# Sums of squares without GpSimd, and one order for all steps of a fused local-attention kernel

### What is the reference?

```python
# x: (2, 1024, 128)
x = x + layernorm(linear_attention(layernorm(x)))   # cumulative sums of outer products, heads of 8
x = x + layernorm(stack(layernorm(x)))

def stack(x):                       # 6 layers, 16 heads of 64, window 32
    for i in range(6):
        x = attn_layer(shift_tokens(x), ...) + x
        x = ffn_layer(shift_tokens(x), ...) + x
    return x

def attn_layer(x, Wqkv, qs, ksc, Wo):
    q, k, v = split(x @ Wqkv)
    q = l2norm(q) * qs              # x / sqrt(sum of 64 squares), for each head
    k = l2norm(k) * ksc
    q, k = rotary(q), rotary(k)
    return local_attention(q, k, v) @ Wo   # softmax over this and the previous window

def ffn_layer(x, g, bln, W1, b1, W2, b2):
    a, gate = split((layernorm(x) * g + bln) @ W1 + b1)
    return a * gelu(gate) @ W2 + b2
```

### Which lines change?

GpSimd's folding is gone, and VectorE reduces all 64 squares of a head. The written-out first and last steps are gone, with their choice of tiles: one loop over 21 steps has a new order of calls on every engine, and leaves out what a step has no block for. The linear attention has a new order on every engine.

```diff
             def norm_square(n, k, use):
-                dve.wait_ge(S[f"{use}_folded"], 2 * (n + 1))
+                dve.wait_ge(S[f"{use}_squared"], 2 * (n + 1))
                 dve.tensor_reduce(ss[:, k * HEADS:(k + 1) * HEADS],
-                                  squares[:, k, :].rearrange("p (h d) -> p h d", h=HEADS)[:, :, 0:DH // 4],
+                                  squares[:, k, :].rearrange("p (h d) -> p h d", h=HEADS),
                                   AX.X, ALU.add).then_inc(S[f"{use}_summed"], 1)
```

ScalarE, end of the step, and VectorE around the maxima:

```diff
                 exp(m - 1, 0)
                 exp(m - 1, 1)
                 copy_probs(m - 1, 0)
-                copy_probs(m - 1, 1)
                 copy_v(m, 0)
-                # next step: stage(m), copy_v(m - 1, 1), log_squares(m - 1), find_roots(m - 1)
+                copy_probs(m - 1, 1)
+                copy_v(m, 1)
+                # next step: stage(m), log_squares(m - 1), find_roots(m - 1)
...
                 ff_polish(m - 2)
-                ff_norm(m - 2)
                 turn_cos(m, 0, "q", 0)
+                ff_norm(m - 2)
                 turn_sin(m, 0, "q", 0)
-                turn_cos(m, 0, "q", 1)
+                norm_square(m, 1, "k")
                 largest(m - 1, 0)
                 ff_gate(m - 2, 0)
+                ff_gate(m - 2, 1)
                 take_max(m - 1, 0)
                 largest(m - 1, 1)
-                ff_gate(m - 2, 1)
                 take_max(m - 1, 1)
+                turn_cos(m, 0, "q", 1)
                 ff_gate(m - 2, 2)
-                norm_square(m, 1, "k")
                 turn_sin(m, 0, "q", 1)
-                sums(m - 1)
-                invert(m - 1)
                 residual2(m - 2)
+                sums(m - 1)
                 norm_square(m, 0, "q")
-                weigh(m - 1, 0)
-                clamp(m)
-                weigh(m - 1, 1)
-                polish(m)
+                invert(m - 1)
+                # next step: clamp(m - 1), weigh(m - 2, 0), weigh(m - 2, 1), polish(m - 1)
```

GpSimd, linear attention (the other engines are put in order about it) and layers:

```diff
-            pool.wait_ge(w_loaded, 32)
+            clear_values(3)
             weigh_qv(0)
             multiply(0)
+            multiply(1)
             weigh_qv(1)
             weigh_qv(2)
-            multiply(1)
             weigh_qv(3)
...
-                tables(m)
-                add(m - 1, 0, "q", 0)
-                add(m - 1, 1, "k", 0)
-                add(m - 1, 1, "k", 1)
-                add(m - 1, 0, "q", 1)
-                scale(m - 1, 1, "k", 0)
-                scale(m - 1, 1, "k", 1)
-                scale(m - 1, 0, "q", 0)
-                scale(m - 1, 0, "q", 1)
-                fold(m, 1, "k")
-                fold(m, 0, "q")
+                tables(m)
+                scale(m - 1, 1, "k", 0)
+                scale(m - 1, 1, "k", 1)
+                scale(m - 1, 0, "q", 0)
+                scale(m - 1, 0, "q", 1)
+                add(m, 1, "k", 0)
+                add(m, 0, "q", 0)
+                add(m, 1, "k", 1)
+                add(m, 0, "q", 1)
```

On TensorE the linear attention now calls, after the projections:

```diff
             turn_queries(0)
             sum_outer(0)
-            turn_queries(1)
-            # the prefix: wait for qv_weighted, add_state(4 .. 7)
             sum_outer(1)
-            read_state(0)
+            add_prefix()
+            turn_queries(1)
+            add_block(1)
+            read_state(0)
```

More of the change, by code:

```diff
@@ L300, in project @@
             def project(i):
+                if i == 0:
+                    pe.wait_ge(w_loaded, 32)
                 pe.wait_ge(keysT_copied, i + 1)
@@ L338, in read_state, with add_prefix, add_block, turn_mixed @@
                 pe.matmul(ps_out, qT[:, f, :], state[:, f % 2, :], start=True, stop=True).then_inc(out_done, 1)
[L340 to L347, removed]
-            turn_queries(1)
[L349 to L352, removed]
-            read_state(0)
-            for f in range(1, FULL):
+            def add_prefix():
+                pe.wait_ge(qv_weighted, PARTS)
+                for s in range(FULL, LB):
+                    add_state(s, s == FULL, s == LB - 1)
+            def add_block(f):
                 pe.wait_ge(state_kept, f)
                 add_state(f - 1, False, True)
[L357 to L360, removed]
+            def turn_mixed(f):
                 pe.wait_ge(norm_m.done, f + 1)
@@ L365, in _ @@
                 pe.transpose(ps_turn[f % 2][:, 0:P], xm[:, f, :], ident).then_inc(x0T_done, 1)
+            turn_keys(0)
+            project(0)
+            turn_keys(1)
+            turn_keys(2)
+            project(1)
+            project(2)
+            turn_keys(3)
+            project(3)
+            turn_queries(0)
+            sum_outer(0)
+            sum_outer(1)
+            add_prefix()
+            turn_queries(1)
+            add_block(1)
+            read_state(0)
+            sum_outer(2)
+            add_block(2)
+            read_state(1)
+            sum_outer(3)
+            add_block(3)
+            read_state(2)
+            read_state(3)
+            turn_mixed(0)
+            turn_mixed(1)
+            turn_mixed(2)
         @block.scalar
@@ L427, in copy_x, with root_x, root_out, root_mixed @@
                    .then_inc(x0T_copied, 1)
+            def root_x(i):
+                norm_x.root(act, i)
+            def root_out(f):
+                norm_o.root(act, f)
+            def root_mixed(f):
+                norm_m.root(act, f)
+            def cast_tables():
+                act.wait_ge(weights.tables_loaded, 16 * weights.TABLES)
+                act.activation(kept.ident16[:, :], ident, ACT.Copy)
+                act.activation(kept.window16[:, :, :], weights.window[:, :, :], ACT.Copy)
             square_x(0)
-            norm_x.root(act, 0)
+            root_x(0)
             square_x(1)
-            norm_x.root(act, 1)
             copy_keys(0)
+            root_x(1)
             square_x(2)
-            norm_x.root(act, 2)
+            root_x(2)
+            square_qv(0)
+            square_x(3)
             copy_keys(1)
-            square_x(3)
-            norm_x.root(act, 3)
-            square_qv(0)
+            root_x(3)
+            root_qv(0)
             copy_keys(2)
-            root_qv(0)
             square_qv(1)
@@ L447, in _ @@
             square_qv(3)
+            copy_queries(0)
             root_qv(3)
[L449 to L463, removed]
+            square_out(0)
+            copy_queries(1)
+            cast_tables()
+            root_out(0)
+            square_out(1)
+            root_out(1)
+            square_mixed(0)
+            root_mixed(0)
+            square_mixed(1)
+            square_out(2)
+            root_mixed(1)
+            root_out(2)
+            scale_mixed(0)
+            square_out(3)
+            square_mixed(2)
+            root_out(3)
+            root_mixed(2)
+            copy_x(0)
+            scale_mixed(1)
+            scale_mixed(2)
+            copy_x(1)
+            copy_x(2)
         @block.vector
@@ L547, in _ @@
             sum_qv(2)
+            make_center()
+            sum_qv(3)
             scale_qv(2)
-            sum_qv(3)
             scale_qv(3)
[L551 to L562, removed]
+            weigh(0)
+            reduce(0)
+            weigh(1)
+            keep_state(0)
+            keep_state(1)
+            reduce(1)
+            add_out(0)
+            weigh(2)
+            add_out(1)
+            reduce(2)
+            keep_state(2)
+            scale_out(0)
+            scale_out(1)
+            weigh(3)
+            add_out(2)
+            keep_state(3)
+            reduce(3)
+            invert_mixed(0)
+            add_out(3)
+            scale_out(2)
+            invert_mixed(1)
+            scale_out(3)
+            invert_mixed(2)
         @block.gpsimd
@@ L574, in _, with clear_values @@
             pool.memset(kept.kT[:, :, :, :], 0.0)
-            for w in range(NW // 2):
+            def clear_values(w):
                 pool.memset(kept.vwin[:, :, w, :, :, :], 0.0)
             def weigh_qv(i):
+                if i == 0:
+                    pool.wait_ge(w_loaded, 32)
                 pool.wait_ge(qv_scaled, i + 1)
@@ L597, in mix @@
                 pool.tensor_tensor(x1[:, f, :], x[:, f, :], o[:, f, :], ALU.add)
-            pool.wait_ge(w_loaded, 32)
+            clear_values(3)
             weigh_qv(0)
             multiply(0)
+            multiply(1)
             weigh_qv(1)
             weigh_qv(2)
-            multiply(1)
             weigh_qv(3)
[L606 to L611, removed]
+            multiply(2)
+            multiply(3)
+            clear_values(2)
+            clear_values(0)
+            mix(0)
+            mix(1)
+            clear_values(1)
+            mix(2)
+            mix(3)
 def layers(nc, weights, kept, x1, x0T, xT, ident, mean_w, center_w, eps, out):
@@ L717, in layers @@
                    "attnT": (("attnT_copied", 2),)}
[L718 to L725, removed]
         held = {(use, n): k for use, _, k in USES for n in range(BLOCKS)}
-        held.update(ELSEWHERE)
```

(219 more changed lines are left out.)

358 lines of the change are left out of this document (7 added, 351 removed).

### What does the profiler show before the change?

How to read it: one execution, slowest core, us unless ns; L and a number is a source line. 1 busy time by engine, 2 the same in 40 slices (tenths; PEclk the granted TensorE clock), 3 DMA queues, 4 the chain that set the end, 5 groups by cost and what they waited for, 6 DMA issues and landing times.

```text
span 435.7 us, 11449 instructions; the slowest of 8 cores (434.0 to 435.7 us)
## 1 busy us (share of the span) xinstructions
PE 385.9 (89%) x4118; PEld 273.7 (63%) x4118; DVE 319.6 (73%) x782; ACT 306.3 (70%) x690; POOL 288.0 (66%) x278
## 2 busy tenths in 40 slices
PE   1782869999999999999999999999999999999975
PEld 0441335677667677667677667677667667666764
DVE  4765497778687787878687787878688787878543
ACT  4517662568777777878777777878777787868565
POOL 9565696976576868677576867667576867668100
PEclk9987788999999999999999999999999999999997
DMA  5992072040637333653508355154724224150500
GB/s 97 234 293 87 12 140 45 2 85 16 116 131 144 78 71 61 182 100 99 96 10 175 102 116 111 28 98 147 143 66 86 50 52 76 23 99 2 98 2 18
DMA packets 94061, 39.06 MB, mean 90 GB/s; under 512 B 82104, under 2 KB 92086, under 8 KB 93238
## 3 DMA queue, kind: packets, MB, share of 16 engines
q1 hardware_dynamic: 93574, 37.82, 40.1%
q10 hardware_dynamic: 432, 0.52, 0.8%
HBM read 18.21 MB, written 0.20 MB: 42 GB/s over the span
## 4 chain that ended last, share of the span: by engine, by line
PE 71%; ACT 5%; issue 3%; DVE 3%; ACTq 0%; DVEq 0%
PE tile L813 19%; PE tile L825 11%; PE pm_a L906 8%; PE tile L869 8%; PE tile L884 8%; PE pm_a L935 5%; PE pm_b L952 3%; ACT pT L1170 2%; PE pm_b L935 2%; PE pm_a L912 2%; PE tile L863 2%; PE pm_b L923 1%; ACT xs L1186 1%; DVE mid L1503 1%; PE pm_b L918 0%
## 5 line engine op out<-in xcount | busy, mean ns | idle before, releaser
L813 PE MATMUL tile<-wqkv,xs 128*128 128x512 f32 x228 | 115.4, 607 | 2.9 <-ACT xs L1116 1.3
L1711 POOL TENSOR_TENSOR squares<-squares 128x512 f32<-128x512 f32 x76 | 76.2, 1004 | 63.1 <-ACT squares L1136 60.0
L1718 POOL TENSOR_TENSOR rot<-rot,root 128x512 f32<-128x512 f32 x76 | 76.9, 1043 | 39.8 <-DVE root L1441 39.7
L1700 POOL TENSOR_TENSOR rot<-rot,rot_sin 128x512 f32<-128x512 f32 x76 | 94.6, 1274 | 0.0
L1395 DVE TENSOR_TENSOR rot<-tile,table 128x512 f32<-128x512 f32 x76 | 52.2, 687 | 38.6 <-ACT squares L1136 32.8
L1407 DVE TENSOR_TENSOR rot_sin<-tile,table 128x256 f32<-128x256 f32 x152 | 56.5, 414 | 0.0
L813 PEld LDWEIGHTS tile<-wqkv,xs 128*128 128x128 f32 x228 | 37.3, 194 | 19.4 <-issue 14.6
L825 PE MATMUL tile<-square,probs 128*128 128x128 f32 x304 | 44.3, 277 | 4.4 <-ACT probs L1157 1.6
L825 PE MATMUL tile<-square,rot 128*128 128x128 f32 x304 | 44.2, 279 | 4.0 <-ACT kT L1129 1.7
L825 PEld LDWEIGHTS tile<-square,probs 128*128 128x128 f32 x304 | 33.6, 140 | 21.8 <-issue 14.9
L825 PEld LDWEIGHTS tile<-square,rot 128*128 128x128 f32 x304 | 36.5, 147 | 15.5 <-issue 9.4
(11 more groups left out here) (142 smaller groups left out, 673.4 us busy)
## 6 DMA issues: line engine op xcount, KB each, us to landing
vwin<-vtok SPq DMA_DIRECT2D x114, 128.0 KB, 3.0
wqkv<-in_wqkv SPq DMA_DIRECT2D x6, 1536.0 KB, 9.3
vwin<-vtok SPq DMA_DIRECT2D x76, 64.0 KB, 2.2
wo<-in_wo SPq DMA_DIRECT2D x6, 512.0 KB, 4.8
w<-in_w SPq DMA_DIRECT2D x6, 341.0 KB, 3.1
scales<-in_scales SPq DMA_DIRECT2D x1, 768.0 KB
w<-in_w SPq DMA_DIRECT2D x12, 64.0 KB
x<-in_x SPq DMA_DIRECT2D x4, 128.0 KB, 5.6
```

The lines of the kernel that those rows point to most:

```text
L813: pe.matmul(dst[:, c * 512:(c + 1) * 512], xs1[:, n % 2, :], wqkv[:, layer % 2, k * INNER + c * 512:k * INNER + (c + 1) * 512], start=True ...
L1700: pool.tensor_tensor(r, r, rot_sin[:, k, heads_of(half), :, :].rearrange("p h a d -> p (h a d)"), ALU.add)\
L1711: pool.tensor_tensor(kept_part, kept_part, added_part, ALU.add).then_inc(S[f"{use}_folded"], 1)
L1718: pool.tensor_tensor(r, r, bcast(root[:, n % 2, heads], 2, DH), ALU.mult)\
```

### What were the times without the change?

| | before |
|---|---|
| median of 3 runs | 438.12 us (437.72 to 438.51) |
| profiled execution | 437.43 us, span 435.7 us on its slowest core |
| spans of the 8 cores | 434.0 to 435.7 us |
| TensorE busy | 385.9 us, 89% |
| VectorE busy | 319.6 us, 73% |
| ScalarE busy | 306.3 us, 70% |
| GpSimd busy | 288.0 us, 66% |
| TensorE / VectorE busy from 200 to 300 us | 96.65 / 78.69 us |
| TensorE / VectorE busy from 400 to 436 us | 26.80 / 16.85 us |

### What was predicted before the run?

The prediction took TensorE to bound the regular steps, at 19.48 us each. Its sum was 438.1 - 3.5 - 3.7 + 2.0 + 3.3 = 436.2 us, range 430.8 to 441.4.

### Did it help?

New time over old: 0.9968, so close to no change.

The changed kernel takes 436.53 us (median of 6 runs, 435.86 to 436.74), the kernel before 437.92 us in the same comparison: ratio 0.9968, 95% interval 0.9956 to 0.9979, so 1.4 us or 0.3% faster.

The account below looks back on a forecast made before the run.

Parts of the forecast that it names:

- four terms of its sum: Whole kernel: 3.5 us less to the first projection, 3.7 less to the residual, 2.0 more over 16 steps, 3.3 more at the end.
- The longer sums go into VectorE's idle time: Regular steps: sums over 1024 elements add 0.81 us twice a step, 1.6 us, expected to fit where VectorE idles.
- A small cost of 0.1 to 0.2 us in each of 16 steps, 2.0 us in sum: Steps: second probabilities copy waits behind a copy of v, staging stands ahead of the next projection; 2 us over 16 steps.
- The start gets 7.2 us shorter: Start: first projection 3.5 us sooner through reordered linear attention, then 3.7 us less to the residual, 47.5 for 51 us.
- The end gets 3.3 us longer: Last two blocks: the common order replaces hand interleaving and was estimated to cost 3.3 us more.
- The mechanism: Last block: scores stand behind the previous block's feed-forward root, exponentials behind GELUs and a table load; 3.3 us together.
- The other part: Last block: its exponentials stand behind the GELUs and a table load; part of the 3.3 us, not sized alone.

### Why the time came out where it was forecast

The forecast was 436.2 us, and 436.5 us was measured. Its premise, that VectorE has room for the longer sums, was right. Of the four terms of its sum one was wrong and three were off in size, and that they came out so close together is luck.

**The longer sums go into VectorE's idle time: right, and the order is why.** A sum of 1024 squares takes 1210 ns for 408 (0.80 us more, against 0.81 forecast), and the regular step is 19.49 us for 19.50. With GpSimd's folds taken out and the sums lengthened in the old order, the step grew to 20.27 us and the kernel to 452.4 us, most of it because TensorE waited 0.86 us a step for VectorE to weigh the attention. The new order turns the second half of q after the maxima and puts a projection between the attention and the turning of its result. VectorE's timeline in a step of the kernel before, and then in one of the changed kernel, with the line of the chain in which TensorE takes the weighed result:

```profile
158.03 0.29 DVE L1510 TENSOR_TENSOR xhat<-xc,pm_b 128x128 f32<-128x128 f32 x1 [0.58 <-PE pm_b L923]
...
160.34 0.68 DVE L1466 TENSOR_REDUCE rowmax<-tile 128x8 f32<-128x512 f32 x1
...
167.29 0.69 DVE L1496 TENSOR_TENSOR probs<-tile,rinv 128x512 f32<-128x512 f32 x1
```

```profile
170.46 0.69 DVE L1279 TENSOR_TENSOR rot<-tile,table 128x512 f32<-128x512 f32 x1
171.07 0.28 DVE L1394 TENSOR_TENSOR xhat<-xc,pm_b 128x128 f32<-128x128 f32 x1
...
171.93 1.21 DVE L1296 TENSOR_REDUCE ss<-squares 128x16 f32<-128x1024 f32 x1
173.06 0.68 DVE L1350 TENSOR_REDUCE rowmax<-tile 128x8 f32<-128x512 f32 x1
...
180.62 1.29 DVE L1380 TENSOR_TENSOR probs<-tile,rinv 128x512 f32<-128x512 f32 x2
...
182.10 0.87 PE tile L874 x8
```

These steps begin with the residual additions at 153.36 and at 166.34 us. The turning of q's second half (`turn_cos`, at 170.46) fills what was a wait of 0.58 us for the spread root, so the maxima start 6.7 us after the residual, where they started at 7.0, in spite of the longer sum before them. The weighing starts at 14.3 us of the step instead of 13.9, but TensorE takes its result at 15.8 (182.10 us) instead of 14.8 (168.13 us). The Trainium skill, "VectorE: DVE Perf Modes", section "The perf-mode tier table", gives a reduction only the basic rate; 768 more columns for 0.80 us, 1.04 ns each, agree with that.

**A small cost of 0.1 to 0.2 us in each of 16 steps, 2.0 us in sum: wrong.** The forecast charged it for the second copy of the probabilities, which waits behind a copy of v, and for the staging of the next block's input ahead of its projection. The regular steps lost nothing (19.49 us for 19.50). ScalarE's timeline shows why:

```profile
178.33 0.60 ACT L1141 ACTIVATE pT<-tile 128x512 f32<-128x512 f32 x1 [0.29 <-PE tile L874]
178.83 0.59 ACT L1118 ACTIVATE vtok<-tile 128x512 f32<-128x512 f32 x1
179.30 0.61 ACT L1141 ACTIVATE pT<-tile 128x512 f32<-128x512 f32 x1
```

Copies of 0.6 us start 0.47 to 0.50 us apart, so the second one is done at 179.91, and the first half of the attention, begun at 179.07, keeps TensorE busy until about 180.05: the two halves run as one piece of 1.97 us. Laid end to end at their full durations the three copies would end at 180.13 us, just too late; their starts are closer. The staging ends at 180.88 us, and the projection follows the attention at 181.04 us with no gap.

**The start gets 7.2 us shorter: too much, it was 5.3.** The linear attention gave 2.7 us until the first projection (3.5 forecast), and with that part alone changed the kernel took 435.8 us, 2.1 us less than before. The stretch from the first projection to the residual of block 1 gave 2.6 us (3.7 forecast). How this second gain divides between the order and the missing folds was not tried; with the folds taken out in the old order and the longer sums in their place, that stretch became 1.9 us longer, so their absence alone is not it.

**The end gets 3.3 us longer: right in direction, too small.** It was 3.8 us on five cores and 5.3 us on the three slowest. This is the main cause of the measured outcome: the start wins 5.3 us and the end gives most of it back, so 1.4 us is left. With the hand-written order of the last three steps put back into the changed kernel the time is 431.2 us, 5.1 us below the changed kernel by the two ratios, and the stretch from the residual of block 15 to that of block 18 is 53.6 us as before.

The mechanism was right in one part: in the last steps there is nothing left to project, and TensorE waits in order for the output projection and the feed-forward root of block 17 while block 18 could be scored; the forecast had named the root and not the output projection. In the changed kernel the scores of block 18 end 12.4 us after block 17 is attended, with the hand-written end 7.3 us. With that end, and in it the output projection alone moved ahead of the scores, the time was 434.1 us, with the root moved too 440.5 us; the second figure holds 1.3 to 2.6 us of a lower clock and longer waits for the root than the changed kernel has. How the 5.1 us divide between the two in the changed kernel itself was not tried. Against them stands a gain: the common loop finishes block 17's attention 1.4 us sooner.

The other part, that the exponentials stand behind the GELUs and a table load, cost nothing net: from the end of the last scores to the last output projection it takes 8.7 us on core 0 of the changed kernel and 8.9 us with the hand-written end. The attention starts 4.5 us after the scores instead of 2.8, but then the output projection follows its start after 4.2 us instead of 6.0, as block 17's feed-forward part is already done. And what I had not seen is that moving block 18's attention in one piece ahead of the feed-forward part does not help: the time was 440.2 us, 2.5 us of it a lower clock. The hand-written end gains by interleaving the two, not by which goes first. And on cores 1, 3 and 6 the clock fell during the last attention (3.51 us on core 6 for 1.95 on core 0), which adds 1.6 us to just those cores that set the time. Without it core 7 would have been the slowest, 1.3 us sooner.

Terms with their measured sizes on core 1, the slowest before and nearly so after: 3.3 us won to the first projection, 3.3 us to the residual of block 1, 0.2 in the regular steps, 5.3 lost to the last residual and 0.5 in the rest: 0.9 us less, as its spans say (435.7 and 434.8). The forecast of the sum was close by luck, because errors cancelled: 1.9 us too much won at the start, 2.0 us lost in the regular steps that were not, and an end forecast 0.5 to 2.0 us too short.

### What carries over to other kernels?

Whether more work on an engine that is 73% busy is free depends on what follows each piece of it: name the wait that it fills and the consumer that it delays. The same 1.6 us a step cost nothing in one order and 0.77 us a step in another. One loop for all steps of a pipeline is right where the bottleneck engine is always full; in the last steps, where a stage has run out, its order leaves that engine waiting, and a written-out end that interleaves the last two blocks was worth 5 us here. Price the ends of a pipeline by themselves, on the chain of waits, on every core.

### What did the runs show of the hardware?

Short gaps near the end were followed by a lower clock on some cores and not on others, in the same kernel and execution: in the last attention of the changed kernel cores 1, 3 and 6 had a granted clock of 0.83 from 410 to 420 us and the other five had 1.00, although all had run at 1.00 from 400 to 410 us, with TensorE busy for 7.3 to 7.9 us on the three and 7.5 to 7.9 us on the five. What decides which core falls stays open. After longer gaps it was lower on every core: with the output projection and the feed-forward root of block 17 moved ahead of the scores in the written-out end, TensorE waited 1.33, 0.54 and 1.30 us for the three steps of the root, and the eight cores showed 0.50 to 0.86 from 405 to 410 us.

The table load of ScalarE took 1.28 us each time and stands in the chain of the changed kernel between the last GELU and the last exponentials; the Trainium skill, "ScalarE: Activation LUTs", section "What ACT_TABLE_LOAD costs", gives about 1283 ns, and this trace agrees with a mean of 1283 ns.
